# Low halves of a recurrent state written chunk by chunk, and gate inputs laid out part by part

## The chip, the cores and the metric

The kernel runs on eight cores of one Trainium2 chip, all launched together and without traffic between them. The metric is the device time of the slowest core in microseconds. Times are medians over several executions; a profiled execution beside them gives the trace.

## The reference, cut to what matters

The reference is a stack of four layers on `x` of shape (4, 512, 256), each a conditioning block followed by a mixture of experts. The part that this change touches is the conditioning block of layer 1, an LSTM over the 512 tokens of a batch with a state of 256:

```
x_proj = einsum('ntd,df->ntf', x, Wx) + b
def step((prev_h, prev_c), xp_t):
    h_bar = xp_t + prev_h @ Wh                       # 1024 gate values
    i, f, o = sigmoid of the first three quarters;  g = tanh of the last
    next_c = f * prev_c + i * g
    next_h = o * tanh(next_c)
```

Each step needs the state of the step before, so the 512 steps are serial. Everything behind layer 1 is computed per token and can follow the recurrence as its tokens become ready.

## The kernel before, in words

Two cores share a batch. Both run the whole LSTM of that batch; each does the later layers for half of the tokens, in three windows of tokens (`WINDOWS`: 0 to 230, 230 to 386, 386 to 512). The 256 state values stand on 128 partitions in two chunks, c = 0 and 1. Products are made from half-precision pairs: a number is kept as a high half and a low half (the rest), and a product is low weights by high data, plus high weights by both halves of the data.

**One step of the recurrence** (the function `step` on each engine; t counts the tokens):

- TensorE (L1440 to L1484). Three PSUM banks hold the gates: `LGA` the gates i, f, g of chunk 0, `LGB` those of chunk 1, `LGO` the gate o of both. The step begins with three matmuls against the identity, which put the gate inputs `XP` of the token into the banks (L1470; 6, 6 and 4 columns). Each waits until the values of the step before have been read out of its bank. Then come the products with the low weights: 3 for `LGA` and 3 for `LGB` from chunk 0 of the high half of the state (`l_hi[0]`), 3 and 3 from chunk 1 (`l_hi[1]`), all at L1457. Behind a wait for both low halves (`l_lo`) come 6 products with the high weights for `LGA` and 6 for `LGB` (L1462), then 8 for `LGO`.
- VectorE (L914 to L942). It adds the two columns of each gate in PSUM (`tensor_reduce`, L925, one per bank), forms the cell (L930, one per chunk, behind ScalarE's tanh), and from `TOG` = tanh(o) and `TC` = tanh(c) the high half of the state, one instruction per chunk (L938). Then it forms the whole state in float32 (L939, into `HT`, where the later layers read it), waits for that result (`l_h`), subtracts the high halves from it for the low halves of both chunks (L941), and scales the cell (L942).
- ScalarE: tanh of the gates of each bank (L678, L678, L680), tanh of the two cells (L683).

**The gate inputs.** `XP` is one half-precision tile of 128 partitions by 8192. For each token it holds 16 neighbouring columns: 8 gate positions, each with a high and a low half. It is filled by units: one unit is one gate position of one tile of 128 tokens, computed by six matmuls (L1399) into a PSUM bank, of which three rotate. ScalarE writes the high half with a bias (L715), then VectorE the low half (L1045), both through `xp_view`. The first 32 tokens' 8 units are made ahead of the recurrence, the other 96 of that tile in steps near the start (stage `xq`, 8 units), and the three other tiles' 24 units one in a step.

**What sets the order.** All queues are written out by hand: between two steps of the recurrence each engine takes the items of one slot of a plan (`PLAN`, `OPENING`), by estimated TensorE work. The items are the layer-0 tiles, the splitting of weights into halves (L671 on ScalarE, L912 on VectorE), and the later layers of windows already done. Every engine runs its queue in order, so an item that stands between two steps can hold up the next step.

Of the kernel before, what the change touches and what calls it, by code (L numbers as in the profile page):

```python
# [9 lines left out]
ALU = mybir.AluOpType  # L10
# [6 lines left out]
P = 128  # L17
BATCHES = 4
T = 512
# [273 lines left out]
def adaln_lstm_moe(nc, a, out, split):  # L293
    with ExitStack() as ctx:
# [69 lines left out]
        TG = sb("TG", [P, 4 * C])  # L364
        TOG, WORK, DC, TC = (sb(n, [P, w]) for n, w in (("TOG", C), ("WORK", 2 * C), ("DC", C), ("TC", C)))

# [28 lines left out]
        l_pre, l_sum, l_gate = ([sem(f"{n}{x}") for x in "abo"] for n in ("l_pre", "l_sum", "l_gate"))  # L395
        l_cell, l_tanh, l_hi = ([sem(f"{n}{x}") for x in "ab"] for n in ("l_cell", "l_tanh", "l_hi"))
        l_h, l_lo = sem("l_h"), sem("l_lo")

# [79 lines left out]
        def xp_view(part, stage, pos, v):  # L478
            lo, hi = tokens(part, stage)
            at = (part[1] - (stage == "xq")) * P  # L480
            return XP[:, :].rearrange("p (t q) -> p t q", q=2 * GC)[:, at + lo:at + hi, 2 * pos + v]

# [346 lines left out]
        def _(dve):  # L829
# [22 lines left out]
            V.tensor_tensor(h0v[:, :, 1], HF0[:, :], h0v[:, :, 0], ALU.subtract)  # L852
            done(l_lo)
            dve.wait_ge(s_lnp, 1)
# [61 lines left out]
            def step(t):  # L916
                n = t + 1
                q = sum(t >= hi for _, hi in WINDOWS)
                width = HT_W[q]
                hv = HT[q % 2][:, 0:C * width].rearrange("p (c s) -> p c s", c=C)[:, :, t - WINDOWS[q][0]]  # L920
                h16 = H16[n % 2][:, :].rearrange("p (c v) -> p c v", v=2)

                for (bank, _, m), ready, summed in zip(GATES3, l_pre, l_sum):
                    dve.wait_ge(ready, n)
                    V.tensor_reduce(bank[:, 8:8 + m], bank[:, 0:2 * m].rearrange("p (m v) -> p m v", v=2), AX.X,  # L925
                                    ALU.add).then_inc(summed, 1)

                for c in range(C):
                    dve.wait_ge(l_gate[c], n)
                    V.scalar_tensor_tensor(WORK[:, 2 * c:2 * c + 2], TG[:, 4 * c:4 * c + 2], 1.0, TG[:, 4 * c + 2:4 * c + 4],  # L930
                                           ALU.add, ALU.mult, accum_out=DC[:, c:c + 1]).then_inc(l_cell[c], 1)

                for c in range(C):
                    dve.wait_ge(l_tanh[c], n)
                    if c == 0:

                        dve.wait_ge(l_gate[2], n)
                    V.scalar_tensor_tensor(h16[:, c, 0:1], TOG[:, c:c + 1], 1.0, TC[:, c:c + 1], ALU.add, ALU.mult).then_inc(l_hi[c], 1)  # L938
                V.scalar_tensor_tensor(hv, TOG[:, :], 1.0, TC[:, :], ALU.add, ALU.mult).then_inc(l_h, 1)  # L939
                dve.wait_ge(l_h, n)  # L940
                V.tensor_tensor(h16[:, :, 1], hv, h16[:, :, 0], ALU.subtract).then_inc(l_lo, 1)  # L941
                V.tensor_scalar(CS, DC[:, :], 0.5, None, ALU.mult)  # L942
# [450 lines left out]
        def _(pe):  # L1393
# [49 lines left out]
            def step(t):  # L1443
# [22 lines left out]
                for (bank, at, m), read in zip(GATES3, l_gate):  # L1466
                    if t:
                        pe.wait_ge(read, t)
                    o = t * 2 * GC + 2 * at
                    PE.matmul(bank[:, 0:2 * m], IDH[:, :], XP[:, o:o + 2 * m], start=True, stop=False)  # L1470

                for c in range(C):
                    pe.wait_ge(l_hi[c], n)
                    for gates in GATES3[0:2]:
                        low(*gates, c)
                pe.wait_ge(l_lo, n)
                for gates, ready in zip(GATES3[0:2], l_pre):
                    high(*gates, 0)
                    high(*gates, 1).then_inc(ready, 1)
                for c in range(C):  # L1480
# [510 lines left out]
```

## Time and profile before

| | |
|---|---|
| median of 3 runs | 1191.08 us (1190.37 to 1191.79) |
| time of the profiled execution | 1194.94 us |
| span of its slowest core (core 2) | 1192.9 us |
| spans of the eight cores | 1177.8 to 1192.9 us |
| busy: TensorE matmul, weight load | 1051.9 us (88%), 951.0 us (80%) |
| busy: VectorE, ScalarE, GpSimd | 880.6 us (74%), 588.7 us (49%), 22.9 us (2%) |
| granted TensorE clock, mean of core 2 | 0.537 |

Busy shares are means over the span. The matmuls of the recurrence are short and overlap in the array, so TensorE counts as busy also where it follows a chain of waits. The recurrence runs from about 57 us to about 1092 us; ahead of it lie the preparation of weights and the first tile, behind it the last window.

### The profile page before, as it was taken

What the parts mean: (1) busy time and instruction counts of PE and PEld (TensorE: products, weight loads), DVE (VectorE), ACT (ScalarE), POOL (GpSimd) and SP (SyncE); (2) the same over time, 40 slices, a digit from 0 to 9 for tenths busy, and PEclk for the clock granted to TensorE, in tenths of its full rate; (3) what the DMA queues carried; (4) which work ended last, traced back from release to release, by engine and by line L of the source; (5) the groups of instructions that cost most, each with busy time, mean ns of one, the idle gap of its engine ahead of it and who ended that gap; (6) DMA issues with size and microseconds to landing.
All of it is one profiled execution on the core that took longest, in us unless ns stands there. A gap on an engine that the chain in (4) does not pass through costs nothing.

```text
span 1192.9 us, 56218 instructions; the slowest of 8 cores (1177.8 to 1192.9 us)
## 1 busy us (share of the span) xinstructions
PE 1051.9 (88%) x22273; PEld 951.0 (80%) x22273; DVE 880.6 (74%) x6976; ACT 588.7 (49%) x3225; POOL 22.9 (2%) x41
## 2 busy tenths in 40 slices
PE   6588898988998988789999999998999889988765
PEld 2377887887888887679999999987999888877754
DVE  1588787888888887877777777778777667777345
ACT  2354655556555555644555554433555553334631
POOL 1001000000000200000000000000000000000000
PEclk9555555555555555555555555555555555555887
DMA  9402354544366553362322322201144440210740
GB/s 272 137 4 68 93 162 132 171 135 161 93 195 187 181 170 108 126 205 83 145 108 110 144 76 107 74 22 54 38 145 180 165 171 30 74 73 18 261 153 3
DMA packets 39940, 144.12 MB, mean 121 GB/s; under 512 B 4562, under 2 KB 5234, under 8 KB 31229
## 3 DMA queue, kind: packets, MB, share of 16 engines
q1 hardware_dynamic: 39197, 139.63, 35.8%
q8 instruction: 174, 2.85, 1.0%
q0 software_dynamic: 480, 0.92, 0.3%
q14 instruction: 89, 0.73, 0.2%
HBM read 114.58 MB, written 25.43 MB: 117 GB/s over the span
## 4 chain that ended last, share of the span: by engine, by line
PE 62%; DVE 14%; issue 12%; ACT 8%; DMA 1%; SPq 1%; DVEq 1%; POOL 0%; POOLq 0%
PE DP L1528 12%; PE LGA L1457 8%; PE LGA L1462 7%; PE AP L1528 6%; PE LGB L1462 6%; PE LGB L1457 6%; PE LGO L1462 4%; PE LGO L1457 4%; PE AP L1426 4%; DVE H L938 3%; ACT TC L683 3%; DVE XP L1045 2%; DVE LGO L925 2%; ACT TOG L680 2%; ACT XP L715 2%
## 5 line engine op out<-in xcount | busy, mean ns | idle before, releaser
L678 ACT ACTIVATE TG<-LGA 128x3 f32<-128x3 f32 x512 | 88.5, 173 | 451.8 <-DVE LGA L925 451.4
L1457 PE MATMUL LGA<-H,WL 128*128 128x1 f16 x3072 | 200.1, 167 | 36.6 <-DVE H L938 19.4
L1457 PEld LDWEIGHTS LGA<-H,WL 128*128 128x128 f16 x3072 | 161.4, 105 | 56.6 <-DVE H L938 48.5
L938 DVE SCALAR_TENSOR_TENSOR H<-TOG,TC 128x1 f16<-128x1 f32 x1024 | 143.2, 163 | 81.9 <-ACT TC L683 39.9
L1457 PE MATMUL LGB<-H,WL 128*128 128x1 f16 x3072 | 194.2, 165 | 4.1 <-issue 4.1
L683 ACT ACTIVATE TC<-DC 128x1 f32<-128x1 f32 x1024 | 163.1, 200 | 9.2
L1457 PEld LDWEIGHTS LGB<-H,WL 128*128 128x128 f16 x3072 | 161.3, 104 | 3.0 <-issue 3.0
L1462 PE MATMUL LGA<-H,WH 128*128 128x2 f16 x3072 | 160.2, 167 | 2.0 <-issue 1.5
L1462 PE MATMUL LGB<-H,WH 128*128 128x2 f16 x3072 | 153.2, 165 | 2.4 <-issue 2.4
L930 DVE SCALAR_TENSOR_TENSOR WORK<-TG 128x2 f32<-128x2 f32 x1024 | 138.1, 158 | 12.6 <-ACT TG L678 6.5
L925 DVE TENSOR_REDUCE LGA<-LGA 128x3 f32<-128x6 f32 x512 | 93.9, 183 | 63.6 <-PE LGA L1462 56.2
L1528 PE MATMUL DP<-GH,EW 128*128 128x115 f16 (+2 forms) x960 | 123.1, 254 | 8.1 <-issue 8.1
L1457 PE MATMUL LGO<-H,WL 128*128 128x1 f16 x2048 | 126.0, 165 | 3.7 <-issue 3.6
L1462 PE MATMUL LGO<-H,WH 128*128 128x2 f16 x2048 | 125.6, 165 | 2.8 <-issue 2.8
L1528 PE MATMUL AP<-QH,EW 128*128 128x115 f16 (+2 forms) x960 | 124.8, 256 | 2.3 <-issue 2.3
L1470 PE MATMUL LGA<-XP,IDH 128*128 128x6 f16 x512 | 101.7, 199 | 27.7 <-ACT TG L678 18.7
L1462 PEld LDWEIGHTS LGA<-H,WH 128*128 128x128 f16 x3072 | 121.8, 105 | 4.0 <-issue 2.9
L1462 PEld LDWEIGHTS LGB<-H,WH 128*128 128x128 f16 x3072 | 121.8, 104 | 2.6 <-issue 2.5
L1470 PEld LDWEIGHTS LGA<-XP,IDH 128*128 128x128 f16 x512 | 76.7, 150 | 51.4 <-ACT TG L678 40.6
L925 DVE TENSOR_REDUCE LGO<-LGO 128x2 f32<-128x4 f32 x512 | 91.4, 178 | 23.8 <-PE LGO L1462 7.6
L1528 PE MATMUL AP<-QL,EW 128*128 128x115 f16 (+2 forms) x480 | 102.9, 255 | 5.6 <-issue 5.6
L1528 PE MATMUL DP<-GL,EW 128*128 128x115 f16 (+2 forms) x480 | 102.0, 254 | 0.0
(293 smaller groups left out, 2653.7 us busy)
## 6 DMA issues: line engine op xcount, KB each, us to landing
EW<-split_weights SPq DMA_DIRECT2D x66, 1024.0 KB, 7.8
EW<-in_stream SPq DMA_DIRECT2D x48, 512.0 KB, 4.9
split_weights<-EW SPq DMA_DIRECT2D x48, 512.0 KB, 6.2
EW<-in_factors SPq DMA_DIRECT2D x32, 256.0 KB, 5.5
EW<-in_factors SPq DMA_DIRECT2D x8, 512.0 KB, 12.2
EW<-in_resident SPq DMA_DIRECT2D x8, 512.0 KB, 13.9
EW<-in_tmpw SPq DMA_DIRECT2D x6, 256.0 KB, 9.7
EW<-in_resident SPq DMA_DIRECT2D x2, 256.0 KB, 14.1
```

Source lines behind the costliest of these rows:

```text
L678: A_.activation(TG[:, 4 * c:4 * c + 3], (LGA, LGB)[c][:, 8:11], ACT.Tanh, scale=1.0 / 128).then_inc(l_gate[c], 1)
L680: A_.activation(TOG[:, :], LGO[:, 8:10], ACT.Tanh, scale=1.0 / 128).then_inc(l_gate[2], 1)
L683: A_.activation(TC[:, c:c + 1], DC[:, c:c + 1], ACT.Tanh, scale=0.5).then_inc(l_tanh[c], 1)
L715: A_.activation(xp_view(part, stage, pos, 0), dbank(part, stage, pos)[:, 0:hi - lo], ACT.Identity, bias=LB0[:, m:m + 1]).then_inc(d_hi, 1)
L925: V.tensor_reduce(bank[:, 8:8 + m], bank[:, 0:2 * m].rearrange("p (m v) -> p m v", v=2), AX.X, ALU.add).then_inc(summed, 1)
L930: V.scalar_tensor_tensor(WORK[:, 2 * c:2 * c + 2], TG[:, 4 * c:4 * c + 2], 1.0, TG[:, 4 * c + 2:4 * c + 4], ALU.add, ALU.mult, accum_out=D ...
L938: V.scalar_tensor_tensor(h16[:, c, 0:1], TOG[:, c:c + 1], 1.0, TC[:, c:c + 1], ALU.add, ALU.mult).then_inc(l_hi[c], 1)
L1426: ins = PE.matmul(AP_[1][:, b * R + rr:b * R + rr + 1], src[:, b * P:(b + 1) * P], HID[:, C + c:C + c + 1], start=row_ == 0 and b == 0, st ...
L1457: ins = PE.matmul(bank[:, 2 * k:2 * k + 1], wh(WL, c, at + k), h[:, 2 * c:2 * c + 1], start=False, stop=False)
L1462: ins = PE.matmul(bank[:, 2 * k:2 * k + 2], wh(WH, c, at + k), h[:, 2 * c:2 * c + 2], start=False, stop=c == C - 1 and k == m - 1)
L1470: PE.matmul(bank[:, 0:2 * m], IDH[:, :], XP[:, o:o + 2 * m], start=True, stop=False)
L1528: return PE.matmul(dst, l_, r_, start=start and j == 0, stop=stop and j == 3 * len(terms) - 1)
```

## The change

The low half of the state is computed per chunk as TC * (1 + TOG) minus the high half, without the float32 state in between. For that a new instruction writes `TOG1` = 1 + TOG. TensorE's high-weight products wait per chunk. The float32 state is written behind the low halves and signals nothing. `XP` is laid out with the 512 tokens of one gate position and half as neighbours: `xp_view` writes 128 neighbouring columns, and the identity matmuls of a step read 6, 6 and 4 columns that lie 512 elements (1,024 bytes) apart.

```diff
-        TOG, WORK, DC, TC = (sb(n, [P, w]) for n, w in (("TOG", C), ("WORK", 2 * C), ("DC", C), ("TC", C)))
+        TOG, TOG1, WORK, DC, TC = (sb(n, [P, w]) for n, w in (("TOG", C), ("TOG1", C), ("WORK", 2 * C), ("DC", C), ("TC", C)))
...
-            return XP[:, :].rearrange("p (t q) -> p t q", q=2 * GC)[:, at + lo:at + hi, 2 * pos + v]
+            return XP[:, :].rearrange("p (q t) -> p q t", t=T)[:, 2 * pos + v, at + lo:at + hi]
...
+                dve.wait_ge(l_gate[2], n)
+                V.tensor_scalar(TOG1[:, :], TOG[:, :], 1.0, None, ALU.add).then_inc(l_og, 1)
                 for c in range(C):
                     dve.wait_ge(l_tanh[c], n)
-                    if c == 0:
-
-                        dve.wait_ge(l_gate[2], n)
                     V.scalar_tensor_tensor(h16[:, c, 0:1], TOG[:, c:c + 1], 1.0, TC[:, c:c + 1], ALU.add, ALU.mult).then_inc(l_hi[c], 1)
-                V.scalar_tensor_tensor(hv, TOG[:, :], 1.0, TC[:, :], ALU.add, ALU.mult).then_inc(l_h, 1)
-                dve.wait_ge(l_h, n)
-                V.tensor_tensor(h16[:, :, 1], hv, h16[:, :, 0], ALU.subtract).then_inc(l_lo, 1)
+                for c in range(C):
+                    dve.wait_ge(l_hi[c], n + 1)
+                    if c == 0:
+                        dve.wait_ge(l_og, n)
+                    V.scalar_tensor_tensor(h16[:, c, 1:2], TC[:, c:c + 1], TOG1[:, c:c + 1], h16[:, c, 0:1],
+                                           ALU.mult, ALU.subtract).then_inc(l_lo[c], 1)
+                V.scalar_tensor_tensor(hv, TOG[:, :], 1.0, TC[:, :], ALU.add, ALU.mult)
                 V.tensor_scalar(CS, DC[:, :], 0.5, None, ALU.mult)
...
-                    o = t * 2 * GC + 2 * at
-                    PE.matmul(bank[:, 0:2 * m], IDH[:, :], XP[:, o:o + 2 * m], start=True, stop=False)
+                    inputs = XP[:, :].rearrange("p (q t) -> p q t", t=T)[:, 2 * at:2 * (at + m), t]
+                    PE.matmul(bank[:, 0:2 * m], IDH[:, :], inputs, start=True, stop=False)
...
-                pe.wait_ge(l_lo, n)
                 for gates, ready in zip(GATES3[0:2], l_pre):
-                    high(*gates, 0)
-                    high(*gates, 1).then_inc(ready, 1)
+                    for c in range(C):
+                        pe.wait_ge(l_lo[c], n)
+                        ins = high(*gates, c)
+                    ins.then_inc(ready, 1)
```

## Rows read from the trace of the kernel before

**Rows 1.** The page: granted clock in 40 slices, and the chain by line.
```profile
PEclk9555555555555555555555555555555555555887
...
PE DP L1528 12%; PE LGA L1457 8%; PE LGA L1462 7%; PE AP L1528 6%; PE LGB L1462 6%; PE LGB L1457 6%; PE LGO L1462 4%; PE LGO L1457 4%; PE AP L1426 4%; DVE H L938 3%; ACT TC L683 3%; DVE XP L1045 2%; DVE LGO L925 2%; ACT TOG L680 2%; ACT XP L715 2%
```

**Rows 2.** Waits: who waited for whom: us in total, times, longest us.
```profile
DVE LGA L925 <- PE LGA L1462: 56.2, 134, 2.5
PEld LGA L1457 <- DVE H L938: 48.5, 185, 0.5
```

**Rows 3.** Timeline, start us then duration us, VectorE, 498.35 to 502.8.
```profile
498.30 0.27 DVE L938 SCALAR_TENSOR_TENSOR H<-TOG,TC 128x1 f16<-128x1 f32 x2 [0.17 <-ACT TC L683]
...
498.82 0.56 DVE L912 SCALAR_TENSOR_TENSOR EW<-EW,GAIN 128x336 f16<-128x336 f32 x1
499.30 0.17 DVE L925 TENSOR_REDUCE LGA<-LGA 128x3 f32<-128x6 f32 x1
...
500.14 0.28 DVE L938 SCALAR_TENSOR_TENSOR H<-TOG,TC 128x1 f16<-128x1 f32 x2
...
501.13 0.76 DVE L1045 SCALAR_TENSOR_TENSOR XP<-DP,LB,XP 128x128 f16<-128x128 f32 x1 [0.36 <-ACT XP L715]
...
502.63 0.26 DVE L938 SCALAR_TENSOR_TENSOR H<-TOG,TC 128x1 f16<-128x1 f32 x2 [0.19 <-ACT TC L683]
```

**Rows 4.** Timeline of ScalarE over the same step.
```profile
500.29 0.81 ACT L715 ACTIVATE XP<-DP,LB 128x128 f16<-128x128 f32 x1
501.99 0.17 ACT L678 ACTIVATE TG<-LGA 128x3 f32<-128x3 f32 x1 [0.89 <-DVE LGA L925]
```

**Rows 5.** Groups by line and shape, ScalarE: busy us, mean ns, idle before.
```profile
L750 ACT ACTIVATE TT<-AP,B 128x115 f32<-128x115 f32 x80 | 23.8, 348 | 3.4 <-PE AP L1528 3.0
...
L715 ACT ACTIVATE XP<-DP,LB 128x128 f16<-128x128 f32 x24 | 19.4, 808 | 1.3
...
L715 ACT ACTIVATE XP<-DP,LB 128x32 f16<-128x32 f32 x8 | 2.7, 396 | 1.6 <-PE DP L1399 1.4
...
L688 ACT ACTIVATE QH<-DP 128x126 f16<-128x126 f32 x3 | 0.8, 276 | 10.2 <-PE DP L1508 8.7 <-PE DP L1528 1.5
```

**Rows 6.** The same view of VectorE.
```profile
L1045 DVE SCALAR_TENSOR_TENSOR XP<-DP,LB,XP 128x128 f16<-128x128 f32 x24 | 18.2, 758 | 8.5 <-ACT XP L715 8.5
...
L950 DVE SCALAR_TENSOR_TENSOR QL<-DP,QH 128x126 f16<-128x126 f32 x3 | 0.9, 290 | 3.2 <-ACT QH L688 3.2
```

**Rows 7.** Timeline of VectorE near 75 us, three units in one step.
```profile
75.22 1.44 DVE L1045 SCALAR_TENSOR_TENSOR XP<-DP,LB,XP 128x96 f16<-128x96 f32 x3
```

**Rows 8.** Timeline ahead of the recurrence, 52.5 to 60 us.
```profile
53.97 3.47 DVE L1045 SCALAR_TENSOR_TENSOR XP<-DP,LB,XP 128x32 f16<-128x32 f32 x8 [0.87 <-ACT XP L715]
```

**Rows 9.** Timeline of one step in which no late filler stands, 825.85 to 827.9 us.
```profile
825.92 0.29 DVE L938 SCALAR_TENSOR_TENSOR H<-TOG,TC 128x1 f16<-128x1 f32 x2
...
826.32 0.16 DVE L941 TENSOR_TENSOR H<-HT,H 128x2 f16<-128x2 f32 x1
...
826.38 0.16 PEld L1457 LDWEIGHTS LGB<-H,WL 128*128 128x128 f16 x3
826.39 0.16 DVE L942 TENSOR_SCALAR TG<-DC 128x2 f32<-128x2 f32 x1
...
826.53 0.24 PEld L1462 LDWEIGHTS LGA<-H,WH 128*128 128x128 f16 x6
...
826.89 0.17 DVE L925 TENSOR_REDUCE LGA<-LGA 128x3 f32<-128x6 f32 x1
...
827.47 0.17 ACT L680 ACTIVATE TOG<-LGO 128x2 f32<-128x2 f32 x1
...
827.77 0.16 DVE L938 SCALAR_TENSOR_TENSOR H<-TOG,TC 128x1 f16<-128x1 f32 x1
```

**Rows 10.** Timeline of a step full of TensorE filler, 601.3 to 603 us.
```profile
602.09 0.16 PEld L1457 LDWEIGHTS LGB<-H,WL 128*128 128x128 f16 x3
602.17 0.24 PEld L1462 LDWEIGHTS LGA<-H,WH 128*128 128x128 f16 x6
```

More of the change, by code:

```diff
@@ L395, in adaln_lstm_moe @@
         l_pre, l_sum, l_gate = ([sem(f"{n}{x}") for x in "abo"] for n in ("l_pre", "l_sum", "l_gate"))
-        l_cell, l_tanh, l_hi = ([sem(f"{n}{x}") for x in "ab"] for n in ("l_cell", "l_tanh", "l_hi"))
-        l_h, l_lo = sem("l_h"), sem("l_lo")
+        l_cell, l_tanh, l_hi, l_lo = ([sem(f"{n}{x}") for x in "ab"] for n in ("l_cell", "l_tanh", "l_hi", "l_lo"))
+        l_og = sem("l_og")
         V, A_, PE, G = nc.vector, nc.scalar, nc.tensor, nc.gpsimd
@@ L852, in _ @@
             V.tensor_tensor(h0v[:, :, 1], HF0[:, :], h0v[:, :, 0], ALU.subtract)
-            done(l_lo)
+            done(l_lo[0])
+            done(l_lo[1])
             dve.wait_ge(s_lnp, 1)
@@ L931, in step @@
                                            ALU.add, ALU.mult, accum_out=DC[:, c:c + 1]).then_inc(l_cell[c], 1)
+                dve.wait_ge(l_gate[2], n)
+                V.tensor_scalar(TOG1[:, :], TOG[:, :], 1.0, None, ALU.add).then_inc(l_og, 1)
                 for c in range(C):
                     dve.wait_ge(l_tanh[c], n)
+                    V.scalar_tensor_tensor(h16[:, c, 0:1], TOG[:, c:c + 1], 1.0, TC[:, c:c + 1], ALU.add, ALU.mult).then_inc(l_hi[c], 1)
+                for c in range(C):
+                    dve.wait_ge(l_hi[c], n + 1)
                     if c == 0:
-                        dve.wait_ge(l_gate[2], n)
-                    V.scalar_tensor_tensor(h16[:, c, 0:1], TOG[:, c:c + 1], 1.0, TC[:, c:c + 1], ALU.add, ALU.mult).then_inc(l_hi[c], 1)
-                V.scalar_tensor_tensor(hv, TOG[:, :], 1.0, TC[:, :], ALU.add, ALU.mult).then_inc(l_h, 1)
-                dve.wait_ge(l_h, n)
-                V.tensor_tensor(h16[:, :, 1], hv, h16[:, :, 0], ALU.subtract).then_inc(l_lo, 1)
+                        dve.wait_ge(l_og, n)
+                    V.scalar_tensor_tensor(h16[:, c, 1:2], TC[:, c:c + 1], TOG1[:, c:c + 1], h16[:, c, 0:1],
+                                           ALU.mult, ALU.subtract).then_inc(l_lo[c], 1)
+                V.scalar_tensor_tensor(hv, TOG[:, :], 1.0, TC[:, :], ALU.add, ALU.mult)
                 V.tensor_scalar(CS, DC[:, :], 0.5, None, ALU.mult)
```

## The prediction

> **What bounds the kernel now.** I read the page first, then the waits, then timelines of single steps. The page [rows 1] shows the clock at 5 tenths through nearly the whole recurrence, TensorE's lower level of 1.2 GHz, and a chain that passes again and again through the recurrence's own instructions on three engines (L1457, L1462, L925, L680, L683, L938), with 12% in the filler of the experts (L1528). So there is not one bound but three, changing from step to step. Where TensorE has much filler, it is the bound: in [rows 10] the first load of L1462 stands 0.08 us behind the last group of L1457, three loads of 0.027 us, no gap. Where it has little, the round trip of the state is: its loads of L1457 waited for the high half of the state in 185 of the 512 steps [rows 2]. And VectorE is it where it has a filler late: the sum L925 of `LGA` found VectorE idle and waiting for TensorE in only 134 steps [rows 2]; in [rows 3] the weight split L912 (498.82, 0.56 us, to 499.38) reaches past the start of that sum at 499.30.
>
> The reader is to see one more thing in the chain of [rows 1]: L715 and L1045, which fill `XP`, have 2% each, some 24 us each at 1192.9 us, although there are only 40 of each. They lie on the path. [Rows 3] and [rows 4] show how: ScalarE writes the high half from 500.29 for 0.81 us, VectorE can begin the low half only at 501.13 and needs 0.76 us, to 501.89; the sum of the gates, queued behind it, has its result only then, and tanh starts at 501.99. From high half to high half this step takes 502.63 - 500.14 = 2.49 us, the one before 500.14 - 498.30 = 1.84 us.
>
> **The change part by part.**
>
> *Filling XP.* Before, the 128 columns of a unit go out 16 elements apart. ScalarE needs 808 ns for them and 396 ns for 32 [rows 5], so 4.3 ns a column. Writes to neighbouring columns of nearly that width take 276 ns without a bias and 348 ns with one and a gelu, both out of PSUM [rows 5]; I take 0.35 us. VectorE's 758 ns stands against 290 ns for the same operation on 126 neighbouring columns [rows 6]; I take 0.29. Then ScalarE is done at 500.64 and VectorE, once behind L942, at about 500.97, and the sum is wanted only from 501.04 on (L938 to L925 takes 0.97 us in [rows 9], 0.90 without the gap treated below). The unit has left the path. The step then costs what its neighbours do: between 1.84 us [rows 3] and 1.78 (the 1.85 us of [rows 9] less the gap treated below), as L912 is not in it; I take 1.80. That is 24 units [rows 5], one in a step each, by 2.49 - 1.80 = 0.69 us: 16.6 us. Bounds: 0.60 and 0.72 us a unit, 14.4 to 17.3.
>
> *The 8 units of the second part of tile 0* lie in four steps near the start. Where a step has three, their L1045 take 1.44 us [rows 7] and push the sum out. At 0.25 us each VectorE would save 0.7 us, but three units are also 18 matmuls of 96 columns on TensorE, which I expect as the next bound. I take 0.5 us for each of the four steps: 2.0 us (1.2 to 2.8).
>
> *The 8 units ahead of the recurrence* are serial: L1045 runs from 53.97 for 3.47 us [rows 8], 0.43 us a unit at 0.35 us each, and the first step waits for the last. With neighbouring columns VectorE's instruction should be near 0.2 us (a third of the columns of the 0.29 us one, and no less than the 0.16 us of the smallest in [rows 9]); the rotation of three banks through ScalarE, VectorE and TensorE limits next. I take 0.28 us a unit, 1.2 us gained (0.5 to 1.7).
>
> *Low halves of the state.* In [rows 9] the loads of L1457 end at 826.46 (826.38 and three by 0.027), but L1462 begins at 826.53: it waits for L941, which starts at 826.32 because it needs the float32 state, and ends at 826.48. After the change the low half of chunk 0 can start as soon as its high half has landed, some 0.2 us behind 825.92, and that of chunk 1 0.2 us behind its own high half at 826.05 (825.92 + 0.29 - 0.16), so at 826.25, ending at 826.41. TensorE needs chunk 0 at 826.46 and chunk 1 at 826.54, so the gap of 0.07 to 0.08 us goes, and what is late next is the products themselves. It is worth something only where the sum waits for TensorE and TensorE waits for the state. If the 134 and the 185 of 512 steps [rows 2] fall together by chance, that is 48 steps; by 0.08, 3.8 us. Bounds: none, and 134 by 0.08 = 10.7 us.
>
> *What VectorE has more of.* One instruction more (`TOG1`) and one low half more. `TOG1` is ready to start when L680 is read, 827.47 + 0.17 + 0.04 = 827.68, and the high half starts at 827.77 [rows 9]. VectorE takes an independent instruction 0.07 us after the last: 826.32 and 826.39 in [rows 9]. So it fits with some 0.02 us to spare, and the idle time before L938 hides it. If that cover were gone, each step bound by the round trip or by VectorE would pay (a rival below). Behind the high halves the order becomes low, low, float32 state, L942; the filler starts at the second high half + 0.20 + 3 by 0.075 = 0.42 us against the 0.41 us of today. Where VectorE's filler is the bound (at most 185 - 48 = 137 steps that also wait for the state), that costs 0.008 us each, 1.1 us (0 to 2). TensorE's extra waits ride on the weight loads; the wait for chunk 1's high half, already there, shows no gap between groups of L1457, and I cost them at nothing. Behind them stand only the products that need those halves.
>
> *Reading XP.* The identity matmuls read 16 columns a step, now 1,024 bytes apart. No row shows TensorE reading such a pattern. From below it is zero: VectorE reads the spread-out high half and writes the spread-out low half in one instruction, and takes 758 ns against ScalarE's 808 for the write alone [rows 5, 6], so the reading added nothing that is seen. From above, I price a column like the excess of the spread-out write, (808 - 348)/128 = 3.6 ns: 0.057 us a step. Where TensorE waits for the state the matmuls are over before; they count in the 512 - 185 = 327 other steps, 0 to 19 us. The nearest row is the read inside L1045, so I take 0.5 ns a column, 0.009 us a step, 2.9 us lost.
>
> The Trainium skill (Advanced Engine Details and Errata, section Memory Cachelines) says that SBUF works in 16-byte lines and that an access pattern with a new line for each access pays, since it takes at least two hits on a line to hide the latency. The spread-out writes of [rows 5, 6] agree with it; for the reads it speaks against this change, since 6 columns lay within 12 bytes and now each has a line of its own. By it the sum would lie at the first rival's time.
>
> *Sum.* -16.6 - 2.0 - 1.2 - 3.8 + 1.1 + 2.9 = -19.6 us. The profiled execution took 1194.94 us with a span of 1192.9 us, 3.9 us above the median of the runs; its steps are those of any run, so I take the sum off both: 1175.3 us profiled, 1191.08 - 19.6 = 1171.5 us in the runs.
>
> **The rivals.**
>
> *Reading XP costs like the writes.* Then 19 instead of 2.9 us go back: 1188 us, which is near no change. For it: the fourfold price of the writes. Against it: the read inside L1045, and that the matmuls are six columns only, of 0.17 us duration each whatever they hold. Chance 0.07.
>
> *The spread-out pattern is not what makes L715 and L1045 slow*, or the unit stays on the path through the wait of VectorE for ScalarE. Then only the small terms are left, -3.8 + 1.1 + 2.9: 1191.3 us. Against it: 96 columns more cost 412 ns more on ScalarE, while no other group there has such a slope. Chance 0.04.
>
> *`TOG1` isn't covered* (the other side). If VectorE holds the high half back until `TOG1` has ended, at 827.68 + 0.16 = 827.84, each step not bound by TensorE's filler gains 0.07 us: it decides from 280 steps on (19.6/0.07). With 185 steps waiting for the state and the VectorE-bound ones beside them, 350 is possible: +24.5 us, 1196 us. Against it: the second high half starts 0.13 us behind the first, before that one's 0.16 us are over [rows 9]. Chance 0.07.
>
> **How the numbers follow.** The forecast holds 0.82, the rivals 0.18. The single bounds of the forecast, taken together the good way, give 17.3 + 2.8 + 1.7 + 10.7 = 32.5 us, and the bad way, with half of the upper price of the reads, 14.4 + 1.2 + 0.5 - 2 - 9.5 = 4.6 us; both at once are unlikely, so the range is 1163 to 1184 us. A measurement of this kernel can tell about 0.2%, 2.4 us, from no change. Faster: the forecast and a part of the first rival, 0.86. Same: the second rival and most of the first, 0.07. Slower: the third, 0.07.
>
> **What would show it.** L715 with 128 columns at 0.28 to 0.36 us and L1045 at 0.27 to 0.33; both gone from the chain; the steps of the 24 units at 1.78 to 1.86 us. In light steps L1462 right behind L1457, and a shortest period near 1.78. L938 still 0.23 us behind the start of L683. The identity matmuls in full steps with their starts as far apart as today; a wider distance is the first rival. I am wrong if L715 stays above 0.6 us, if the unit steps stay above 2.1 us because of something else in VectorE's queue, or if ordinary light steps grow.

## The result, and the profile after

The changed kernel takes 1186.28 us (1185.13 to 1188.46, 7 runs) against 1191.08 us (1190.37 to 1191.99, 7 runs): ratio 0.9962, interval 0.9951 to 0.9974. It is 4.8 us faster; 19.6 us were forecast, and the time lies above the range. The profiled execution took 1186.0 us with a span of 1184.0 us on core 7. That of before took 1194.94 us, 3.9 us above its median, so differences between the two traces come out some 4 us larger than those between the medians.

The page of the changed kernel has busy time by engine, and the chain that ended last, by engine and by line (before's lines: [rows 1]).

```profile
PE 1033.9 (87%) x22273; PEld 932.9 (79%) x22273; DVE 970.6 (82%) x8000; ACT 567.8 (48%) x3225; POOL 22.4 (2%) x41
...
PE 43%; DVE 32%; issue 13%; ACT 9%; DMA 1%; SPq 1%; DVEq 1%; POOL 0%; POOLq 0%
PE DP L1534 10%; DVE H L944 6%; PE LGA L1462 6%; PE AP L1534 5%; DVE EW L913 5%; PE LGA L1467 4%; PE LGB L1467 4%; DVE H L938 4%; PE LGB L1462 4%; ACT TC L683 4%; DVE WORK L931 3%; ACT TG L678 3%; PE LGO L1467 3%; PE LGO L1462 3%; DVE LGA L926 2%
```

Two things have changed in the chain. The instructions that fill `XP` (L715 and now L1050) are no longer among its lines of 2% and more: over the whole chain they held 45.6 us before and hold 3.0 us now. And VectorE holds 32% of it, where it had 14% before (DVE in the same line of before's page):

```profile
PE 62%; DVE 14%; issue 12%; ACT 8%; DMA 1%; SPq 1%; DVEq 1%; POOL 0%; POOLq 0%
```

Of these 32% the new low halves (L944) are the largest part with 6%, ahead of the weight split (L913). It looks as if the expected gain was made, and something on VectorE took most of it back; the experiments below separate the two.

The groups of the changed kernel, VectorE by line and shape (busy us, mean ns, idle before):

```profile
L944 DVE SCALAR_TENSOR_TENSOR H<-TC,TOG,H 128x1 f16<-128x1 f32 x1024 | 181.9, 220 | 1.2 <-issue 1.2
L938 DVE SCALAR_TENSOR_TENSOR H<-TOG,TC 128x1 f16<-128x1 f32 x1024 | 139.4, 163 | 22.1
L1050 DVE SCALAR_TENSOR_TENSOR XP<-DP,LB,XP 128x128 f16<-128x128 f32 x24 | 8.3, 345 | 0.0
```

The same view of ScalarE:

```profile
L715 ACT ACTIVATE XP<-DP,LB 128x128 f16<-128x128 f32 x24 | 8.8, 367 | 0.1
```

L715 went from 808 to 367 ns and the low half of a unit from 758 to 345 ns [rows 5, 6]. But L944 and L938, both one column wide with two data inputs, differ: 220 against 163 ns. The high half takes a constant 1.0 as its scalar (the factor or summand that is the same for a whole row), the low half takes `TOG1`, one value per partition.

The waits of the changed kernel (us in total, times, longest us) answer to [rows 2]:

```profile
PEld LGA L1462 <- DVE H L938: 61.2, 201, 0.6
...
DVE LGA L926 <- PE LGA L1467: 35.9, 95, 1.6
```

The sum of the gates found VectorE idle and waiting for TensorE in 134 steps before, now in 95: in 39 steps more VectorE is no longer early. The loads of the low weights (now L1462) wait for the high half in 201 steps, 185 before: TensorE is early more often.

The timeline of VectorE in the changed kernel (start us, duration us) shows where the time goes, in steps like those of [rows 3]. First the 8 units ahead of the recurrence, then a step with a weight split, then a step with a unit of `XP`:

```profile
54.79 2.66 DVE L1050 SCALAR_TENSOR_TENSOR XP<-DP,LB,XP 128x32 f16<-128x32 f32 x8 [0.76 <-ACT XP L715]
...
486.99 0.26 DVE L938 SCALAR_TENSOR_TENSOR H<-TOG,TC 128x1 f16<-128x1 f32 x2
487.19 0.35 DVE L944 SCALAR_TENSOR_TENSOR H<-TC,TOG,H 128x1 f16<-128x1 f32 x2
487.46 0.15 DVE L946 SCALAR_TENSOR_TENSOR HT<-TOG,TC 128x2 f32<-128x2 f32 x1
487.53 0.16 DVE L947 TENSOR_SCALAR TG<-DC 128x2 f32<-128x2 f32 x1
487.60 0.56 DVE L913 SCALAR_TENSOR_TENSOR EW<-EW,GAIN 128x336 f16<-128x336 f32 x1
488.08 0.17 DVE L926 TENSOR_REDUCE LGA<-LGA 128x3 f32<-128x6 f32 x1
...
488.92 0.26 DVE L938 SCALAR_TENSOR_TENSOR H<-TOG,TC 128x1 f16<-128x1 f32 x2
...
492.79 0.26 DVE L938 SCALAR_TENSOR_TENSOR H<-TOG,TC 128x1 f16<-128x1 f32 x2
...
493.40 0.35 DVE L1050 SCALAR_TENSOR_TENSOR XP<-DP,LB,XP 128x128 f16<-128x128 f32 x1
493.69 0.17 DVE L926 TENSOR_REDUCE LGA<-LGA 128x3 f32<-128x6 f32 x1
...
494.57 0.29 DVE L938 SCALAR_TENSOR_TENSOR H<-TOG,TC 128x1 f16<-128x1 f32 x2
```

The step with a unit takes 494.57 - 492.79 = 1.78 us; it was 2.49 [rows 3]. The step with a weight split takes 488.92 - 486.99 = 1.93 us; it was 1.84. From the first high half to the split are 487.60 - 486.99 = 0.61 us, before 498.82 - 498.30 = 0.52 [rows 3]. Two low halves take 0.35 us together, that is 0.35 - 0.22 = 0.13 from the start of one to the start of the other, and the float32 state comes 0.27 us behind the first of them.

I read the period of every step (first high half to first high half) in both traces, grouped by the work that VectorE had between the scaling and the sum in the kernel before:

| steps of before with | count | sum of periods, after minus before |
|---|---|---|
| no filler on VectorE | 76 | -1.8 us |
| up to 0.5 us | 170 | -3.6 us |
| 0.5 to 0.6 us (one weight split) | 154 | +9.2 us |
| 0.6 to 0.8 us (the 24 units and others) | 79 | -12.8 us |
| over 0.8 us | 32 | +0.4 us |

The recurrence went from 1033.5 to 1024.9 us. The 24 units alone gave 59.41 - 42.66 = 16.7 us. The median step with one weight split grew from 1.854 to 1.944 us, while that without filler stayed (1.900 and 1.901 us).

### The profile page after: what moved, and what is told of

It is laid out like the page before. It is cut to its first block, busy times and chain, and to the rows that moved or that the text cites. A ratio compares the mean times of both kernels' runs of the same rounds, so it can differ in the third digit from the quotient of the medians.

```text
span 1184.0 us, 57243 instructions; the slowest of 8 cores (1173.4 to 1184.0 us)
## 1 busy us (share of the span) xinstructions
PE 1033.9 (87%) x22273; PEld 932.9 (79%) x22273; DVE 970.6 (82%) x8000; ACT 567.8 (48%) x3225; POOL 22.4 (2%) x41
## 4 chain that ended last, share of the span: by engine, by line
PE 43%; DVE 32%; issue 13%; ACT 9%; DMA 1%; SPq 1%; DVEq 1%; POOL 0%; POOLq 0%
PE DP L1534 10%; DVE H L944 6%; PE LGA L1462 6%; PE AP L1534 5%; DVE EW L913 5%; PE LGA L1467 4%; PE LGB L1467 4%; DVE H L938 4%; PE LGB L1462 4%; ACT TC L683 4%; DVE WORK L931 3%; ACT TG L678 3%; PE LGO L1467 3%; PE LGO L1462 3%; DVE LGA L926 2%
## 5 line engine op out<-in xcount | busy, mean ns | idle before, releaser
L1462 PE MATMUL LGA<-H,WL 128*128 128x1 f16 x3072 | 200.6, 167 | 46.4 <-DVE H L938 38.1
L1462 PEld LDWEIGHTS LGA<-H,WL 128*128 128x128 f16 x3072 | 161.5, 105 | 69.9 <-DVE H L938 61.2
L1462 PE MATMUL LGB<-H,WL 128*128 128x1 f16 x3072 | 194.0, 165 | 1.6 <-issue 1.6
L944 DVE SCALAR_TENSOR_TENSOR H<-TC,TOG,H 128x1 f16<-128x1 f32 x1024 | 181.9, 220 | 1.2 <-issue 1.2
L683 ACT ACTIVATE TC<-DC 128x1 f32<-128x1 f32 x1024 | 160.0, 198 | 16.7 <-DVE WORK L931 0.7
L1462 PEld LDWEIGHTS LGB<-H,WL 128*128 128x128 f16 x3072 | 161.2, 104 | 0.4 <-issue 0.4
L938 DVE SCALAR_TENSOR_TENSOR H<-TOG,TC 128x1 f16<-128x1 f32 x1024 | 139.4, 163 | 22.1
L1467 PE MATMUL LGA<-H,WH 128*128 128x2 f16 x3072 | 154.6, 165 | 2.1 <-issue 1.5
L931 DVE SCALAR_TENSOR_TENSOR WORK<-TG 128x2 f32<-128x2 f32 x1024 | 133.9, 158 | 16.7
L1462 PE MATMUL LGO<-H,WL 128*128 128x1 f16 x2048 | 125.7, 165 | 2.2 <-issue 2.2
L926 DVE TENSOR_REDUCE LGA<-LGA 128x3 f32<-128x6 f32 x512 | 85.7, 167 | 42.4 <-PE LGA L1467 35.9
```

The source lines that it names most:

```text
L683: A_.activation(TC[:, c:c + 1], DC[:, c:c + 1], ACT.Tanh, scale=0.5).then_inc(l_tanh[c], 1)
L944: V.scalar_tensor_tensor(h16[:, c, 1:2], TC[:, c:c + 1], TOG1[:, c:c + 1], h16[:, c, 0:1], ALU.mult, ALU.subtract).then_inc(l_lo[c], 1)
L1462: ins = PE.matmul(bank[:, 2 * k:2 * k + 1], wh(WL, c, at + k), h[:, 2 * c:2 * c + 1], start=False, stop=False)
L1467: ins = PE.matmul(bank[:, 2 * k:2 * k + 2], wh(WH, c, at + k), h[:, 2 * c:2 * c + 2], start=False, stop=c == C - 1 and k == m - 1)
```

## The experiments

Each time is a median of 4 to 12 runs, with the kernel before timed beside it on the same chip (medians 1190.2 to 1191.1 us). Kernels are compared by their distance to that.

**Each half of the change alone.** `xp_only` has the new layout (`xp_view` and the identity matmuls) and the low halves of before; `lo_only` has the new low halves and the layout of before.

> The kernel before with the new layout of XP alone. Theory 1 (the layout gains what the prediction said, and the new low halves give most of it back on VectorE): in the changed kernel's trace the 24 unit steps lost 16.7 us, the steps near the start 2.0 and the stretch ahead of the recurrence 0.9, so 19.6 us less than 1191.1: 1171.5 us, within 2 us. Theory 2 (the gain of the layout is absorbed by a later wait or by slower reading of XP): 1183 to 1188 us, like the changed kernel.

> The kernel before with the new low halves alone, XP laid out as before. Theory 1: slower than before by what the layout alone gains beyond the 4.8 us of both, 14 to 15 us: 1205 us, with VectorE's instruction L944 at 0.22 us instead of 0.16 and steps with one weight split near 1.93 instead of 1.85 us. Theory 2: the low halves are harmless, 1187 to 1191 us.

Measured: `xp_only` 1172.98 us, ratio 0.9850 (0.9837 to 0.9864), 17.2 us faster. `lo_only` 1202.80 us, ratio 1.0102 (1.0087 to 1.0118), 12.6 us slower. The sum is -4.6 us, the change did -4.8: the two parts add up. The prediction's terms for the layout, -16.6 - 2.0 - 1.2 + 2.9, make -16.9 us, and -17.2 came; its terms for the low halves, -3.8 + 1.1, make -2.7 us, and +12.6 came. The miss lies in the low halves.

**The operand, taken out.** The low half with a constant in place of `TOG1`. It then is TC minus the high half, so the gate o is left out of the low half of the state; all instructions, waits and positions stay.

```diff
-                    V.scalar_tensor_tensor(h16[:, c, 1:2], TC[:, c:c + 1], TOG1[:, c:c + 1], h16[:, c, 0:1],
+                    V.scalar_tensor_tensor(h16[:, c, 1:2], TC[:, c:c + 1], 1.0, h16[:, c, 0:1],
```

> The changed kernel in which the low halves take the constant 1.0 in the place of the operand TOG1, one value per partition; number and order of instructions and waits stay. The low half of the state is then TC minus the high half, so it leaves out the gate o in it. Theory 1a (the operand read per partition makes the instruction long and lets nothing start behind it for 0.13 us): low halves 0.16 us long and 0.08 to 0.09 us apart, the weight split again 0.51 us behind the first high half, time 1166 to 1172 us. Theory 1b (it is the additional instruction and the wait for the high half, whatever the operand): 1180 us or more.

Measured: 1166.25 us, ratio 0.9802 (0.9787 to 0.9818): 24.0 us faster than before, where the change was 4.8. The operand costs 19.2 us. With the constant, the group of L944, and then VectorE's timeline:

```profile
L944 DVE SCALAR_TENSOR_TENSOR H<-TC,H 128x1 f16<-128x1 f32 x1024 | 138.3, 163 | 1.4 <-issue 1.4
```

```profile
486.93 0.26 DVE L938 SCALAR_TENSOR_TENSOR H<-TOG,TC 128x1 f16<-128x1 f32 x2
487.13 0.26 DVE L944 SCALAR_TENSOR_TENSOR H<-TC,H 128x1 f16<-128x1 f32 x2
487.30 0.16 DVE L946 SCALAR_TENSOR_TENSOR HT<-TOG,TC 128x2 f32<-128x2 f32 x1
487.37 0.16 DVE L947 TENSOR_SCALAR TG<-DC 128x2 f32<-128x2 f32 x1
487.44 0.58 DVE L913 SCALAR_TENSOR_TENSOR EW<-EW,GAIN 128x352 f16<-128x352 f32 x1
```

L944 takes 163 ns, the float32 state comes 0.17 us behind the first low half instead of 0.27, and the split at 0.51 instead of 0.61 us behind the first high half. The recurrence is 20.1 us shorter than in the changed kernel (1004.8 us), and the median step with one split is 1.843 us.

**The operand, put elsewhere.** To see that it is the operand and not something of the low halves, `scale_pointer` is the layout alone with the factor of L942 read from a column of 0.5.

```diff
-                V.tensor_scalar(CS, DC[:, :], 0.5, None, ALU.mult)
+                V.tensor_scalar(CS, DC[:, :], HALFC[:, 0:1], None, ALU.mult)
```

> The new layout alone, with the factor 0.5 of the last VectorE instruction of a step read from a column, one value per partition, in the place of the constant; nothing else moves. Theory 1a (such an operand costs 0.06 us and holds back what is behind it): that instruction 0.22 us long, the filler starts 0.055 us later, the 154 steps with one weight split grow by 0.05 us, and the time is 1179 to 1182 us. If the operand as such costs nothing and the price was one of the order of instructions, 1173 us within 1.5 us.

Measured: 1182.44 us, ratio 0.9931 (0.9917 to 0.9944), 8.6 us faster than before and so 8.7 us behind the layout alone, 0.4 us above the range of the theory. The group of the scaling in `xp_only` (L942), then in this kernel (L944), and then VectorE's timeline here:

```profile
L942 DVE TENSOR_SCALAR TG<-DC 128x2 f32<-128x2 f32 x512 | 83.1, 162 | 0.0
```

```profile
L944 DVE TENSOR_SCALAR TG<-DC,HALFC 128x2 f32<-128x2 f32 x512 | 113.8, 222 | 0.0
```

```profile
486.70 0.22 DVE L944 TENSOR_SCALAR TG<-DC,HALFC 128x2 f32<-128x2 f32 x1
486.83 0.58 DVE L914 SCALAR_TENSOR_TENSOR EW<-EW,GAIN 128x352 f16<-128x352 f32 x1
```

The scaling takes 222 ns where it takes 162 with the constant, and the next instruction follows 0.13 us behind its start, not 0.07. It is another operation (`tensor_scalar`), another place and another type of result, and has the same price.

**Is `TOG1` covered?** The layout alone, with the instruction for `TOG1` added at its place and read by nobody. As in the changed kernel, the wait for the gate o moves from the high half to it.

```diff
+                dve.wait_ge(l_gate[2], n)
+                V.tensor_scalar(TOG1[:, :], TOG[:, :], 1.0, None, ALU.add)
...
-                        dve.wait_ge(l_gate[2], n)
```

> The new layout alone, with the instruction that writes 1 + TOG put in ahead of the high halves and its result unused. If the wait of VectorE for tanh of the cell covers it, as the prediction had it, the time is that of the layout alone, 1173 us, within 1.5 us. If it holds the high halves back by 0.07 us (the prediction's third rival), 13 to 25 us more.

Measured: 1171.29 us, ratio 0.9834 (0.9821 to 0.9846), overlapping the interval of `xp_only` (0.9837 to 0.9864). By its own distance to before it is 2.5 us better than `xp_only`, not worse, so differences of that size between kernels of different batches say nothing. The high half starts 0.236 us behind L683 (median), as in `xp_only` (0.235). A cost is not seen; the third rival, 13 to 25 us, falls.

**The scaling moved into an idle place.** If VectorE's queue behind the high halves sets many steps, taking L942 out of it should pay 0.07 us in each. In `xp_scale_early` it stands between the float32 state and the wait for it, without another edit to the layout alone; in `after_scale_early` (the changed kernel otherwise) ahead of the high halves, behind the waits for both cells.

```diff
+                V.tensor_scalar(CS, DC[:, :], 0.5, None, ALU.mult)
                 dve.wait_ge(l_h, n)
                 V.tensor_tensor(h16[:, :, 1], hv, h16[:, :, 0], ALU.subtract).then_inc(l_lo, 1)
-                V.tensor_scalar(CS, DC[:, :], 0.5, None, ALU.mult)
```

```diff
+                for c in range(C):
+                    dve.wait_ge(l_cell[c], n)
+                V.tensor_scalar(CS, DC[:, :], 0.5, None, ALU.mult)
                 dve.wait_ge(l_gate[2], n)
                 V.tensor_scalar(TOG1[:, :], TOG[:, :], 1.0, None, ALU.add).then_inc(l_og, 1)
...
-                V.tensor_scalar(CS, DC[:, :], 0.5, None, ALU.mult)
```

> The new layout of XP alone, and the scaling of the cell (the last VectorE instruction of a step) put between the float32 state and the low halves, where VectorE waits 0.12 us for its own result. If VectorE's queue behind the high halves is the bound of the 154 steps with one weight split (theory 1), each becomes 0.04 to 0.075 us shorter, down to the round trip near 1.81 us: 6 to 11 us less than the layout alone, 1161 to 1166 us. If the round trip of the state is the bound there (theory 2), within 1 us of the layout alone.

> The changed kernel, with the scaling of the cell moved to the idle place of VectorE ahead of the high halves. VectorE's queue behind the high halves then is one instruction, 0.075 us, shorter. If that queue bounds the steps with one weight split (theory 1), they fall from 1.93 to 1.86 us and the time to 1173 to 1177 us. If the changed kernel loses its time elsewhere, 1184 to 1187 us.

Measured: `xp_scale_early` 1169.43 us, ratio 0.9819 (0.9806 to 0.9832), 3.6 us better than the layout alone and short of what I expected. Its median step with a split is 1.854 us (1.863 in the layout alone), with the high weights again 0.61 us behind the high half, as in a step of before without a split [rows 9]: in the layout alone the queue and the round trip lie within 0.01 us of each other, so a shorter queue meets the round trip at once and gains little, while a longer one costs in full. That is what the change ran into. `after_scale_early` 1203.34 us, ratio 1.0109 (1.0095 to 1.0122): 17.1 us worse than the changed kernel, on the wrong side of both theories.

**The state chunk by chunk, without the operand.** Against the changed kernel: each high half is followed by its own float32 value, then the low halves are subtractions per chunk; `TOG1` and its operand are gone.

```diff
-                V.tensor_scalar(TOG1[:, :], TOG[:, :], 1.0, None, ALU.add).then_inc(l_og, 1)
                 for c in range(C):
                     dve.wait_ge(l_tanh[c], n)
                     V.scalar_tensor_tensor(h16[:, c, 0:1], TOG[:, c:c + 1], 1.0, TC[:, c:c + 1], ALU.add, ALU.mult).then_inc(l_hi[c], 1)
+                    V.scalar_tensor_tensor(hv[:, c:c + 1], TOG[:, c:c + 1], 1.0, TC[:, c:c + 1], ALU.add, ALU.mult).then_inc(l_h, 1)
                 for c in range(C):
-                    dve.wait_ge(l_hi[c], n + 1)
...
+                    dve.wait_ge(l_h, 2 * t + 1 + c)
+                    V.tensor_tensor(h16[:, c, 1:2], hv[:, c:c + 1], h16[:, c, 0:1], ALU.subtract).then_inc(l_lo[c], 1)
```

The scaling stands ahead of the high halves as above in `state_by_chunk`, on ScalarE behind the tanh of the cells in `state_by_chunk_act` (first line below), between the two low halves in `state_by_chunk_mid` (the others).

```diff
+                A_.activation(CS, DC[:, :], ACT.Copy, scale=0.5)
...
                     V.tensor_tensor(h16[:, c, 1:2], hv[:, c:c + 1], h16[:, c, 0:1], ALU.subtract).then_inc(l_lo[c], 1)
+                    if c == 0:
+                        V.tensor_scalar(CS, DC[:, :], 0.5, None, ALU.mult)
```

> A version meant to have both: the new layout; the float32 state written per chunk, each right behind its high half, and the low halves per chunk by subtraction from it, so without an operand per partition; the scaling in the idle place ahead of the high halves. The low half of chunk 0 should start at 0.30 us and that of chunk 1 at 0.42 us behind the first high half, TensorE's gap ahead of L1467 fall from 0.08 to 0.02 us, the filler start at 0.49 us. Theory 1: steps with one weight split at 1.80 us, time 1160 to 1165 us. If the later second high half (0.15 instead of 0.13 us) holds TensorE up, 1169 us or more.

> The version with the float32 state per chunk, but with the scaling of the cell on ScalarE, behind the two tanh of the cell. In the run before it stood ahead of the high halves on VectorE, waited for the accumulated sum of the cell until 0.19 us behind the start of its read, and pushed the first high half from 0.235 to 0.305 us behind L683. If that delay was what that version lost (theory), the first high half is back at 0.235, the low halves stay at 0.29 and 0.41, the filler starts at 0.48 us, steps with one weight split take 1.80 to 1.82 us: 1161 to 1166 us. If ScalarE's additional 0.17 us a step holds its filler back, or the later second high half counts, 1169 us or more.

> The same with the scaling on VectorE between the two low halves. Theory: first high half at 0.235 us behind L683, second low half at 0.44 instead of 0.41, filler at 0.52 us; steps with one weight split 1.83 to 1.85 us: 1165 to 1170 us, between the other version and the layout alone. If VectorE's queue behind the high halves doesn't matter, the same time as the version with the scaling on ScalarE, within 1 us.

Measured: 1188.87 us (0.9982, 0.9973 to 0.9991), 1184.73 us (0.9950, 0.9934 to 0.9965), 1188.06 us (0.9975, 0.9962 to 0.9988). All lie 18 to 24 us above the upper end of what I expected, wherever the scaling stood, so the scaling was not the cause. In the three traces the low halves stand where I wanted them, but the first high half starts 0.305 us (median) behind the tanh of its cell (L683); in `xp_only` and in the changed kernel it is 0.235.

**The order of two waits.** What the three have in common with each other, and not with `xp_only`, is that the wait for the gate o (`l_gate[2]`) is written ahead of the wait for the tanh. Both belong to one instruction, the first high half. `waits_swapped` is the layout alone with that order.

```diff
                 for c in range(C):
-                    dve.wait_ge(l_tanh[c], n)
                     if c == 0:
                         dve.wait_ge(l_gate[2], n)
+                    dve.wait_ge(l_tanh[c], n)
```

> The new layout alone, with only the order of the two waits ahead of the first high half exchanged: tanh(o) first, then tanh of the cell. In the last versions the trace shows that the wait written last becomes an instruction of its own (L937, 0.02 us), and that the high half starts 0.07 us behind it. In the order of before, the late signal (tanh of the cell) is on the high half itself and the separate wait is over 0.13 us earlier. Theory: the first high half starts 0.305 instead of 0.235 us behind L683, each step bound by the round trip or by VectorE gains 0.07 us, some 200 to 300 steps: 1187 to 1194 us. If the order doesn't matter: 1173 us within 1.5 us.

Measured: 1180.92 us, ratio 0.9920 (0.9905 to 0.9935), 9.3 us faster than before and so 7.9 us behind `xp_only`. That is between the two expectations: a cost is there, and smaller than I expected. Three views of `waits_swapped`: the timeline of one step, the line 936 (the wait for the tanh) by itself, and the idle time of VectorE ahead of the high halves that ended with L683 (us, times, longest):

```profile
486.61 0.32 ACT L683 ACTIVATE TC<-DC 128x1 f32<-128x1 f32 x2
486.91 0.23 DVE L937 SCALAR_TENSOR_TENSOR H<-TOG,TC 128x1 f16<-128x1 f32 x2 [0.22 <-ACT TC L683]
```

```profile
L936 DVEq EVENT_SEMAPHORE  x512: 21/21/21, 58.4 to 1079.5; - x171
```

```profile
DVE H L937 <- ACT TC L683: 116.0, 512, 0.6
```

The same three of `xp_only`, where line 937 is the wait for the gate o:

```profile
487.11 0.30 ACT L683 ACTIVATE TC<-DC 128x1 f32<-128x1 f32 x2
487.35 0.26 DVE L938 SCALAR_TENSOR_TENSOR H<-TOG,TC 128x1 f16<-128x1 f32 x2 [0.17 <-ACT TC L683]
```

```profile
L937 DVEq EVENT_SEMAPHORE  x512: 21/21/21, 59.3 to 1071.7; - x171
```

```profile
DVE H L938 <- ACT TC L683: 38.0, 212, 0.5
```

In both kernels one wait is left on the high half itself, and the one written last has become an instruction of its own (21 ns) ahead of it. If its signal is the late one, the high half starts at 0.30 us behind L683, else at 0.24. Why the whole loss is smaller than 0.07 us a step: the second high half then follows 0.077 us behind the first and not 0.127 (medians), since the tanh of its cell has ended by then, and what stands behind it starts only 0.01 to 0.02 us later; the median step with one split takes 1.878 us against 1.863.

**The same kernels with the late wait written first.**

```diff
-                for c in range(C):
-                    dve.wait_ge(l_cell[c], n)
+                dve.wait_ge(l_cell[C - 1], n)
                 V.tensor_scalar(CS, DC[:, :], 0.5, None, ALU.mult)
-                dve.wait_ge(l_gate[2], n)
                 for c in range(C):
                     dve.wait_ge(l_tanh[c], n)
+                    if c == 0:
+                        dve.wait_ge(l_gate[2], n)
```

`state_by_chunk_2` has both parts, `state_by_chunk_act_2` only the second (its scaling is on ScalarE), `after_scale_early_2` only the first.

> The changed kernel with the scaling in the idle place ahead of the high halves again, but behind a single wait, for the cell of chunk 1. Theory: no separate wait instruction stands behind the late signal, the high half is back near 0.235 us behind L683, and VectorE's queue behind the high halves is 0.075 us shorter than in the changed kernel: steps with one weight split 1.85 to 1.87 us, time 1172 to 1178 us. If instructions in that place delay the high half in any case: 1184 us or more.

> The version with the float32 state per chunk and the scaling ahead of the high halves, now with one wait for the cell and with tanh of the cell waited for first and tanh(o) second. Theory: first high half at 0.235 us behind L683, low halves 0.29 and 0.41 us behind it, filler at 0.48; steps with one weight split 1.80 to 1.82 us, time 1160 to 1166 us, the fastest so far. Rival: the per-chunk order itself costs, 1169 us or more.

> The same with the scaling on ScalarE behind its two tanh of the cell. Theory: as the version with the scaling on VectorE, within 3 us, since either engine does it beside the path; if ScalarE's additional 0.17 us holds its fillers back, 3 us slower or more.

Measured, all three times as expected: `after_scale_early_2` 1175.20 us, ratio 0.9881 (0.9861 to 0.9902), 27.4 us better than with two waits (its high half starts 0.273 us behind L683, not the 0.235 that I expected). `state_by_chunk_2` **1161.28 us**, ratio 0.9770 (0.9746 to 0.9794), 26.8 us better than with the waits the other way. `state_by_chunk_act_2` 1161.62 us, ratio 0.9764 (0.9746 to 0.9782), 22.2 us better, each by its own distance to before, and by nothing but the order of two waits. Here the order costs far more than in `waits_swapped`, because the four instructions high, state, high, state follow each other at 0.07 us anyway and have no slack that takes up a late start: the first high half starts 0.234 us behind L683 and not 0.304, the split 0.480 us behind the high half in both, and the median step with one split takes 1.804 us and not 1.875. `state_by_chunk_act`, the worse of the two:

```profile
487.50 0.31 ACT L683 ACTIVATE TC<-DC 128x1 f32<-128x1 f32 x2
487.81 0.16 DVE L938 SCALAR_TENSOR_TENSOR H<-TOG,TC 128x1 f16<-128x1 f32 x1 [0.23 <-ACT TC L683]
```

VectorE in `state_by_chunk_2`, from the scaling to the weight split:

```profile
483.30 0.17 DVE L935 TENSOR_SCALAR TG<-DC 128x2 f32<-128x2 f32 x1
483.42 0.16 DVE L940 SCALAR_TENSOR_TENSOR H<-TOG,TC 128x1 f16<-128x1 f32 x1
483.50 0.15 DVE L941 SCALAR_TENSOR_TENSOR HT<-TOG,TC 128x1 f32<-128x1 f32 x1
483.57 0.15 DVE L940 SCALAR_TENSOR_TENSOR H<-TOG,TC 128x1 f16<-128x1 f32 x1
483.64 0.15 DVE L941 SCALAR_TENSOR_TENSOR HT<-TOG,TC 128x1 f32<-128x1 f32 x1
483.71 0.28 DVE L944 TENSOR_TENSOR H<-HT,H 128x1 f16<-128x1 f32 x2
483.91 0.57 DVE L913 SCALAR_TENSOR_TENSOR EW<-EW,GAIN 128x352 f16<-128x352 f32 x1
```

The split starts 0.49 us behind the first high half, against 0.61 in the changed kernel, and the low halves are early enough that the high weights follow the low ones without a gap (0.540 us behind the first high half, against 0.611 in before, medians). The median step with one split is 1.804 us. It leaves out no part of the computation and beats both kernels: 29.0 us under before and 24.2 under the change, each by its own distance to before.

## Why the prediction was wrong, by its own steps

**The step that failed is "What VectorE has more of".** It put the filler 0.42 us behind the second high half against 0.41, and the cost at 1.1 us (0 to 2). In the step shown above it starts 0.51 us behind (487.60 against 486.99 + 0.26 - 0.16 = 487.09), and with the constant in `lo_immediate` 0.41 (487.44 against 487.03). I had counted the low halves as instructions like any other, spaced by 0.075 us. With an operand per partition each takes 0.220 us, and what stands behind it starts 0.13 us behind its start and not 0.07. In `lo_immediate` the low halves stand 0.10 us apart, since the second waits for its high half, so the two operands together cost 0.10 us a step where VectorE's queue is the bound: the median step with one split takes 1.944 us with them and 1.843 without. Taken out, this gave back 19.2 us (20.1 us in the recurrence of the two traces).

The number of such steps was too low as well. I had allowed 137. Step by step, 256 of 511 are over 0.05 us longer in the changed kernel than in `lo_immediate`, 30.0 us together, and a few others are shorter by 10 us. So the size per step was wrong by a factor of twelve (0.10 us and not 0.008), and the number of steps by nearly two.

With 19.2 us added, the sum is -19.6 + 19.2 = -0.4 us against -4.8 measured. The rest lies in two terms: the low halves without the operand gave 6.7 us where 2.7 net were taken, and the layout 17.2 where 16.9 were.

The price stood in the trace of before, in a place I did not look at. Two groups of VectorE there, by line and shape:

```profile
L1079 DVE SCALAR_TENSOR_TENSOR RW<-DP,GE,RW 115x256 f32<-115x256 f32 x17 | 8.1, 478 | 0.2
...
L950 DVE SCALAR_TENSOR_TENSOR KL<-DP,KH 128x256 f16<-128x256 f32 x8 | 3.4, 422 | 1.3 <-ACT KH L688 0.8
```

Of one operation and 256 columns out of PSUM, the one whose scalar is a name (`GE`, a column per partition) takes 56 ns more than the one with a constant. In these views an operand per partition shows as one name more on the right of the arrow. The types of the results differ, so the pair alone is a hint, not a proof; it was enough for an upper bound of the term.

**Filling XP.** Right in its mechanism: 367 and 345 ns (0.35 and 0.29 expected; the second has the bias column as its operand, which fits the same 0.06 us that I left out above). Both all but left the chain. Unit steps 42.66/24 = 1.78 us, in the range given, -16.7 us against -16.6. The nearness is in part luck: in `xp_only`, where the low halves are those of before, the same 24 steps gave 15.4 us, so 1.3 us of the 16.7 came from the low halves.

The Trainium skill (Advanced Engine Details and Errata, section Memory Cachelines) ties a pattern's speed to how many of its accesses fall on one line. The trace agrees with it for the writes, by the 808 and 367 ns.

**The second part of tile 0, and the units ahead of the recurrence.** The first ten steps are 2.0 us shorter in sum, 2.0 expected. L1050 ahead of the recurrence runs for 2.66 us in place of 3.47 [rows 8], 0.33 us a unit, not 0.28; from the first of ScalarE's to the last of VectorE's the stretch went from 3.90 to 2.99 us, 0.9 us gained where 1.2 were expected.

**Low halves of the state.** The gap is gone: the high weights start 0.54 us behind the first high half, 0.61 before (medians), and the shortest period of a step is 1.774 us (1.795 before; near 1.78 expected). Its worth was hidden behind the operand. `lo_immediate` lies 6.7 us under `xp_only`, within the bounds of none and 10.7, above the 2.7 net that I took.

**Reading XP.** On TensorE nothing of the 2.9 us is seen. Two timelines in steps full of filler, from the first identity matmul to the first product with the low weights. Before:

```profile
601.75 0.21 PE L1470 MATMUL LGA<-XP,IDH 128*128 128x6 f16 x1
601.88 0.22 PE L1457 MATMUL LGA<-H,WL 128*128 128x1 f16 x3
```

The changed kernel:

```profile
602.24 0.21 PE L1475 MATMUL LGA<-XP,IDH 128*128 128x6 f16 x1
...
602.37 0.22 PE L1462 MATMUL LGA<-H,WL 128*128 128x1 f16 x3
```

Both 0.13 us, and the period of such a step is 2.000 us in one and 1.999 in the other. The steps in which this distance is under 0.14 us are 255 of 512 before and 269 in `xp_only`, where the layout alone differs; the first rival, with 0.057 us more for each step, would have pushed them over it. The first rival falls. The same section of the Trainium skill spoke against these reads of six columns on six lines; the record of such a matmul is 4 ns longer (`LGB`, median 168 to 172 ns), and what stands behind it starts no later. What the times can't settle is a term as small as 2.9 us: the median step with one split takes 1.863 us in `xp_only` against 1.854 before, 1.4 us over 154 steps, and where these 0.009 us come from stays open.

**The rivals.** The first two fall with the rows above, the third with `xp_and_sum`. The first rival's time, 1188 us, is within 2 us of the measured 1186.28, but by chance: its mechanism is not there. The true one, a dearer kind of instruction, was not among the four cases. The prediction called itself wrong "if ordinary light steps grow". Steps without filler on VectorE did not grow (1.900 and 1.901 us); those with one weight split did, from 1.854 to 1.944 us.

**Further steps of mine that failed, in the experiments.** `xp_scale_early` missed because I had not counted on the round trip being so near. `after_scale_early` and the three `state_by_chunk` kernels missed for another reason: I rewrote the waits and took their order for a matter of writing. And `waits_swapped` shows a smaller loss than I expected of it.

## What to carry to other kernels

Where many short instructions of one engine stand in a row on the path, price each by a row with the same kinds of operands, not only by the same operation and width: here a scalar read per partition cost 0.06 us each time, and two of them a step took back 19.2 of 24.0 us. When an instruction has two waits, write the one that comes late first, and look in the trace for a separate semaphore instruction in front of it; here the same waits in the other order cost 8 and 22 us. And run each part of a double change by itself: the sum of -17 and +13 us looks like a change that does almost nothing.

## What the runs showed of the hardware that I had not expected

- A scalar operand per partition on VectorE: 0.220 us against 0.163 (`scalar_tensor_tensor`), 0.222 against 0.162 (`tensor_scalar`), and the next instruction 0.13 us behind in place of 0.07. Two of them a step cost 19.2 us, one 8.7. Through what in the engine it comes no run shows.
- Of two waits of one instruction, the one written last is an instruction of its own in the queue (21 ns); as the late one it delays the start by 0.07 us (0.235 to 0.305 us behind L683, in `xp_only` and `waits_swapped`).
- In `after_scale_early` the high half stood 0.345 us behind L683, and still 0.273 in `after_scale_early_2`: an instruction in an "idle place" that itself waits for a late result pushes what stands behind it.
- Left open: in a few of the 512 steps, the same in several versions, VectorE pauses once for some 0.2 to 0.3 us between two instructions with no releaser shown (the 1.2 us "issue" of L944's group above are of this kind). It is in before too, and its cause stays open.
